# Two layer norms of a graph network: statistics and scaling folded into one pass per chunk

## The chip, the cores and the metric

The kernel runs on one core of one Trainium2 chip. The metric is the time on the device in microseconds, the median of several runs. The core has TensorE (PE in the profile, its weight loads PEld), VectorE (DVE), ScalarE (ACT), GpSimd (POOL) and SyncE (SP), which issues most of the DMAs.

## The reference

A graph of 12,500 nodes with 256 features and 200,000 edges passes two layers. Each layer's result is added to the features, and each sum goes through a layer norm without weights:

```python
def _layernorm(x, axis=-1, eps=1e-05):
    m = jnp.mean(x, axis=axis, keepdims=True)
    v = jnp.var(x, axis=axis, keepdims=True)
    return (x - m) / jnp.sqrt(v + eps)

    edge_index = jnp.stack([src, dst])
    x = _layernorm(x + _L0_gnn_ref(x, edge_index, edge_attr_18, ...), axis=-1)
    x = _layernorm(x + _L1_gnn_ref(x, edge_index, L1_gnn_W_r, ...), axis=-1)
    return x
```

The first layer is an attention over the edges of each node: its sums of weighted values are divided by the sums of the weights. The second projects the normed features to four numbers per node (the stalks, `x @ W_r + b_r`), adds differences of stalks over the edges into a flow, and gives `gelu(flow @ W_o + b_o)`. Only the ends of the layers and the two norms matter here.

## The kernel before

The program is a row of stages, each a block of its own with a barrier at its end: projection and counting, placing, sorting of the edges, attention (`attend`), the settle stage (`finish_attention`), the flow (`diffuse`) and the finish stage (`finish`). All 12,500 rows of 256 numbers stay in one tile, `all_sums` [128 partitions, 98 blocks, 272], 128 rows to a block. The first 256 columns of a block are the features, the other 16 the attention's denominators.

Settle and finish both work in 14 chunks (CHUNKS) of 7 blocks (CHUNK), in loops over two chunks (HALF rounds), with the first and the last rounds written out; `h` is the half of a double buffer. `move_chunks` (L1176) does the same for the DMAs of the sync queue, where the last chunk has 6 full blocks and one of 84 rows.

Class `Norm` (L1188) has the norm. `take` (L1210) makes the statistics of a chunk with seven bn_stats (the trace calls them BATCH_NORM_STATS2). `combine` (L1225 to L1234) works on the statistics of all 98 blocks at once, after the last chunk: eight small operations on VectorE, a Sqrt on ScalarE (`root`, L1238), a reciprocal. `apply` (L1243, L1245) then subtracts the mean and multiplies by the scale, a chunk at a time, from `all_sums` into the double buffer `normal`.

In settle, VectorE first turns the denominators into reciprocals (L1289, L1291). Then for each chunk it multiplies by them (L1300), takes the statistics of the chunk before (L1210), and adds x (L1306), which the sync queue has loaded (L1278). After `combine` it applies the norm chunk by chunk and adds the bias to the stalks of the chunk before (L1315). TensorE transposes the normed chunk (L1360) into PSUM, ScalarE copies it to `normalT` (L1341) and writes the normed chunk back to `all_sums` (L1343), and TensorE multiplies `normalT` with the weight of 4 columns (L1368). Transposes and stalk matmuls of a chunk follow each other on TensorE: a chunk's matmuls come before the transposes of the next. One DMA at the end (L1283) stores all stalks, and the next stage gathers from them.

In finish, VectorE lends a chunk's flow to a tile (L1644), TensorE transposes it (L1697), ScalarE copies it to `flowT` (L1679), TensorE widens it by W_o (L1703), ScalarE makes the Gelu into `bent` (L1684), VectorE adds it to `all_sums` (L1659) and takes the statistics of the chunk before. After `combine`, VectorE applies the norm and the sync queue stores each chunk from `normal` to the output (L1626); the chunk after next waits for that store, since it has the same half of the buffer.

Engines wait through semaphores with fixed counts. Within an engine everything runs in the order of the program; so the order in which each engine's function calls its parts is the schedule.

## Time and profile before

| | us |
|---|---|
| median of 3 runs | 8101.79 |
| lowest, highest | 8097.73, 8103.48 |
| the profiled execution | 8129.19 |
| span of its trace | 8127.5 |
| settle, first row to the first row of the next stage | 5529.15 to 5780.34 |
| finish, first row to the end | 7981.16 to 8127.5 |

The profile shows one execution, with times from the span's start. A line of the timeline has the start, the duration, the engine, the line, the operation with output and input, how many instructions it groups, and in brackets the idle time of the engine ahead of it and what ended it. The duration of a group of n instructions goes from the first start to the last end; two instructions of one engine can overlap by about 0.1 us. In the chain of work that ended last, a line has start, duration, engine or DMA, tile and line.

### The profile page before, as it was taken

How to read it: one execution, taken by the hardware profiler on the slowest of the kernel's cores; microseconds unless marked ns; L12 is line 12 of the kernel's file. 1: busy time of each engine (PE TensorE's matmuls, PEld its weight loads, DVE VectorE, ACT ScalarE, POOL GpSimd, SP SyncE). 2: the span in 40 equal slices, each digit the busy share in tenths (PEclk: the TensorE clock that was granted, in tenths of full speed). 3: DMA queues.
4: the chain of work that ended last, by engine and by line, in shares of the span. 5: the costliest groups of instructions: out<-in, count | busy, mean ns of one | idle time of the engine just before them, and what ended most of it. 6: DMA issues, size and time to landing. Idle time of an engine off the chain costs nothing. (4 is left out here: it accounts for less than half of the span.)

```text
span 8127.5 us, 189912 instructions
## 1 busy us (share of the span) xinstructions
PE 6545.1 (81%) x41984; PEld 4810.6 (59%) x41985; DVE 5869.3 (72%) x21098; ACT 4240.9 (52%) x12397; POOL 4980.8 (61%) x4940
## 2 busy tenths in 40 slices
PE   7857777776774999999999999984788888888884
PEld 3445555555553877777777777773444444444443
DVE  9957777777775888888888888877455555555557
ACT  2223333333332666666656665651577777777773
POOL 0047777777775656566656665650477777777771
PEclk9966666666666999999999999995788888888887
DMA  3330000000001655555655555572311111111112
GB/s 96 110 137 19 19 19 19 19 19 19 19 19 49 168 162 163 159 166 164 166 157 161 163 165 162 162 150 68 11 14 14 14 14 14 14 14 14 14 14 65
DMA packets 653241, 633.15 MB, mean 78 GB/s; under 512 B 186600, under 2 KB 568143, under 8 KB 653008
## 3 DMA queue, kind: packets, MB, share of 16 engines
q0 software_dynamic: 211328, 358.86, 18.7%
q1 hardware_dynamic: 413456, 246.43, 11.2%
q10 hardware_dynamic: 28224, 25.70, 0.9%
q14 instruction: 202, 1.65, 0.1%
q8 instruction: 31, 0.51, 0.0%
HBM read 540.28 MB, written 90.16 MB: 78 GB/s over the span
## 5 line engine op out<-in xcount | busy, mean ns | idle before, releaser
L799 POOL DMA_INDIRECT attend_kv<-kv_dram,attend_rec x1680 | 1737.6, 1034 | 1192.3 <-PE attend_sum_ps L1082 687.4
L1448 POOL DMA_INDIRECT diffuse_far<-stalks_dram,diffuse_rec x1680 | 1671.6, 995 | 803.2 <-issue 510.4
L591 POOL DMA_INDIRECT records_dram<-sort_rec,sort_row x1564 | 1568.0, 1003 | 524.2 <-issue 487.2
L1561 PE MATMUL diffuse_flow_ps<-diffuse_placed,diffuse_dst_hot 128*128 128x392 f32 x3360 | 1661.7, 611 | 216.0 <-DVE diffuse_placed L1524 215.4
L1082 PE MATMUL attend_sum_ps<-attend_kv,attend_hot 128*128 128x272 f32 x3360 | 1144.2, 427 | 109.6 <-DVE attend_kv L932 94.3
L577 ACT ACTIVATE sort_table<-sort_table_ps 128x98 f32<-128x98 f32 x1568 | 396.6, 253 | 1457.5 <-PE sort_table_ps L558 1398.3
L547 PE MATMUL sort_other_ps<-all_ident,sort_src_f 128*128 128x128 f32 x1568 | 668.3, 426 | 589.5 <-DVE sort_junk_r L506 580.3
L561 PE MATMUL sort_first_ps<-sort_table,sort_hot_pT 128*128 128x98 f32 x3136 | 1045.6, 433 | 0.0
L1524 DVE SCALAR_TENSOR_TENSOR diffuse_placed<-all_row,diffuse_of,diffuse_differs 128x392 f32<-128x392 f32 x1680 | 1010.3, 623 | 0.4 <-PE diffuse_flow_ps L1561 0.3
L953 DVE TENSOR_TENSOR all_sums<-all_sums,attend_sum_ps 128x272 f32 x1680 | 727.6, 433 | 263.5 <-PE attend_sum_ps L1082 236.5
L561 PEld LDWEIGHTS sort_first_ps<-sort_table,sort_hot_pT 128*128 128x128 f32 x3136 | 792.7, 310 | 85.0 <-ACT sort_hot_pT L579 0.3
L547 PEld LDWEIGHTS sort_other_ps<-all_ident,sort_src_f 128*128 128x128 f32 x1568 | 304.6, 194 | 766.8 <-DVE sort_junk_r L506 723.0
L1561 PEld LDWEIGHTS diffuse_flow_ps<-diffuse_placed,diffuse_dst_hot 128*128 128x128 f32 x3360 | 576.8, 215 | 240.9 <-DVE diffuse_placed L1524 219.9
L1082 PEld LDWEIGHTS attend_sum_ps<-attend_kv,attend_hot 128*128 128x128 f32 x3360 | 529.8, 199 | 167.7 <-issue 106.1
L1075 PE MATMUL attend_qk_ps<-attend_q,attend_hotT 128*128 128x128 f32 x3360 | 609.2, 278 | 0.0
L820 ACT ACTIVATE attend_hot<-all_row,attend_rec 128x128 f32<-128x128 f32 x1680 | 534.1, 390 | 142.2 <-PE attend_sum_ps L1082 142.2
L506 DVE SCALAR_TENSOR_TENSOR sort_junk_r<-sort_other_ps,sort_src_f,sorting_after 128x128 bf16<-128x128 f32 x1568 | 542.4, 346 | 64.7 <-PE sort_other_ps L547 51.4
L932 DVE TENSOR_TENSOR attend_kv<-attend_kv 128x512 f32<-128x512 f32 x840 | 572.4, 682 | 0.0
L1075 PEld LDWEIGHTS attend_qk_ps<-attend_q,attend_hotT 128*128 128x128 f32 x3360 | 525.1, 196 | 71.4 <-issue 4.8
L1505 DVE TENSOR_TENSOR diffuse_differs<-diffuse_far,diffuse_near 128x32 f32<-128x32 f32 x210 | 42.5, 202 | 705.5 <-DMA diffuse_far<-stalks_dram,diffuse_rec 705.5
L1570 PEld LDWEIGHTS diffuse_near_ps<-diffuse_stalk_parts,diffuse_hotT 128*128 128x128 bf16 x1680 | 193.2, 115 | 604.1 <-issue 556.5
L1074 PE MATMUL attend_qk_ps<-attend_rpe,attend_recT 114*128 114x256 bf16 x1680 | 470.2, 280 | 97.0 <-ACT attend_hotT L828 95.5
(237 smaller groups left out, 14363.7 us busy)
## 6 DMA issues: line engine op xcount, KB each, us to landing
attend_q<-queries_dram SPq DMA_DIRECT2D x1680, 64.0 KB
attend_kv<-kv_dram,attend_rec POOLq DMA_INDIRECT x1680
diffuse_far<-stalks_dram,diffuse_rec POOLq DMA_INDIRECT x1680
records_dram<-project_blank SPq DMA_DIRECT2D x30, 868.0 KB, 22.1
attend_rec<-records_dram SPq DMA_DIRECT2D x210, 124.0 KB
diffuse_rec<-records_dram SPq DMA_DIRECT2D x210, 124.0 KB
records_dram<-sort_rec,sort_row POOLq DMA_INDIRECT x1564
kv_dram<-project_kv ACTq DMA_DIRECT2D x98, 192.0 KB, 2.2
```

What stands on the lines that cost most here:

```text
L506: nc.vector.scalar_tensor_tensor(junk_r[:, j], other_ps[j % 2][:, :], src_f[:, h, j:j + 1], c["after"][:, :], ALU.is_equal, ALU.mult, accu ...
L547: nc.tensor.transpose(other_ps[j % 2][:, :], src_f[:, h, j:j + 1].to_broadcast([P, P]), c["ident"][:, :]).then_inc(turned, 1)
L561: nc.tensor.matmul(first_ps[j % 2][:, :], hot_pT[:, j % 2], table[:, j % 2], start=True, stop=True).then_inc(looked_up, 1)
L591: nc.gpsimd.indirect_dma_start(rec_dram[:, :], bass.IndirectOffsetOnAxis(ap=row[0:parts, h, j:j + 1], axis=0), rec[0:parts, h, j], None).t ...
L799: nc.gpsimd.indirect_dma_start(kv[:, turn.slot, t, 0:DH + DIM], None, kv_dram[:, :], bass.IndirectOffsetOnAxis(ap=rec[:, turn.slot, t, DST ...
L932: nc.vector.tensor_tensor(values, values, pair[:, :, DH + DIM:].unsqueeze(3).to_broadcast([P, 2, H, DV]), ALU.mult).then_inc(weighted, 1)
L953: nc.vector.tensor_tensor(into, into, sum_ps[t % 2][:, 0:SUM], ALU.add).then_inc(tile_added, 1)
L1075: last = nc.tensor.matmul(qk_ps[u % 2][:, w, 0:DH], hotT[:, turn.slot, t], q[:, t], start=False, stop=True)
L1082: nc.tensor.matmul(sum_ps[t % 2][:, 0:SUM], hot[:, s.slot, t], kv[:, s.slot, t, DH:], start=True, stop=True).then_inc(tile_summed, 1)
L1448: nc.gpsimd.indirect_dma_start(far[:, turn.slot, t], None, stalks_dram[:, :], bass.IndirectOffsetOnAxis(ap=rec[:, turn.slot, t, DST:DST + ...
L1524: nc.vector.scalar_tensor_tensor(placed[:, t], spread(c["row"][:, 0:NB], STALK), of[:, turn.slot, t:t + 1], over(differs[:, turn.slot, t], ...
L1561: nc.tensor.matmul(flow_ps[:, :, :], dst_hot[:, turn.slot, t], placed[:, t], start=False, stop=False).then_inc(tile_into, 1)
```

## The change

Both norm stages keep what they compute and change how they get to it.

- Statistics are merged per chunk: `merge` makes mean and variance of a block with bn_aggr, `guard` adds the epsilon, `root` takes the Sqrt, `invert` the reciprocal, and `centre` makes the shift, minus mean times scale. `combine` is gone.
- Scaling goes to ScalarE: `apply` is one activation (Identity) per block of 256 columns, with scale and bias from a column each, in place in `all_sums`. The double buffer `normal` is gone, and so is the copy back; TensorE and the output DMA read `all_sums`.
- In settle the chunks pass through all steps in one loop: VectorE's statistics lag one chunk, its reciprocal and shift two, its add to the stalks five. ScalarE scales chunk g - 1 and copies the transposes of g - 2 in a step. TensorE transposes chunk g ahead of the matmuls of g - 1.
- The stalks are stored in 14 pieces. They stand behind the x loads in the sync queue.
- In finish the Sqrt is taken for batches of 5, 5 and 4 chunks, and from chunk 7 on ScalarE scales one finished chunk after each Gelu chunk. Seven are left for the end. On TensorE and ScalarE the transpose of chunk g + 1 goes ahead of chunk g's widening.
- All loops of the two stages are written out, with constant addresses.

```diff
 def chunk_rows(sums, g):
-    return sums[:, bass.ds(g * CHUNK, CHUNK), 0:DIM]
+    return sums[:, g * CHUNK:(g + 1) * CHUNK, 0:DIM]
...
-def move_chunks(engine, move):
+def move_chunks(move):
+    for g in range(CHUNKS - 1):
+        move(g, 0, CHUNK, P)
+    move(CHUNKS - 1, 0, WHOLE, P)
+    move(CHUNKS - 1, WHOLE, 1, NLAST)
...
 class Norm:
-        self.normal = k.sb("normal", [P, 2, CHUNK, DIM])
...
-    def combine(self, dve):
...
-        v.tensor_tensor(self.within[:, :], self.within[:, :], self.between[:, :], ALU.add).then_inc(self.guarded, 1)
-        dve.wait_ge(self.rooted, 1)
-        then(v.reciprocal(self.scale[:, :], self.between[:, :]))
...
-    def apply(self, dve, sums, g, h):
...
+    def take(self, dve, sums, g):
+        dve.wait_ge(self.rows_ready, g + 1)
+        for b in range(g * CHUNK, (g + 1) * CHUNK):
+            self.nc.vector.bn_stats(self.all_stats[:, b, :], sums[:, b, 0:DIM]).then_inc(self.stats_ready, 1)
+
+    def merge(self, dve, g):
+        dve.wait_ge(self.stats_ready, CHUNK * (g + 1))
+        for b in range(g * CHUNK, (g + 1) * CHUNK):
+            self.nc.vector.bn_aggr(self.moments[:, b, :], self.all_stats[:, b, :]).then_inc(self.merged, 1)
+
+    def guard(self, dve, g):
+        mine = slice(g * CHUNK, (g + 1) * CHUNK)
+        dve.wait_ge(self.merged, CHUNK * (g + 1))
+        self.nc.vector.tensor_scalar(self.guarded_var[:, mine], self.moments[:, mine, 1], NORM_EPS, None, ALU.add).then_inc(self.guarded, 1)
+
+    def root(self, act, first, last):
+        mine = slice(first * CHUNK, last * CHUNK)
+        act.wait_ge(self.guarded, last)
+        self.nc.scalar.activation(self.deviation[:, mine], self.guarded_var[:, mine], ACT.Sqrt).then_inc(self.rooted, last - first)
+
+    def invert(self, dve, g):
+        mine = slice(g * CHUNK, (g + 1) * CHUNK)
+        dve.wait_ge(self.rooted, g + 1)
+        self.nc.vector.reciprocal(self.scale[:, mine], self.deviation[:, mine]).then_inc(self.inverted, 1)
+
+    def centre(self, dve, g):
+        mine = slice(g * CHUNK, (g + 1) * CHUNK)
+        dve.wait_ge(self.inverted, g + 1)
+        self.nc.vector.scalar_tensor_tensor(self.shift[:, mine], self.moments[:, mine, 0], -1.0, self.scale[:, mine], ALU.mult, ALU.mult).then_inc(self.scales_ready, 1)
+
+    def apply(self, act, sums, g):
+        act.wait_ge(self.scales_ready, g + 1)
+        for b in range(g * CHUNK, (g + 1) * CHUNK):
+            self.nc.scalar.activation(sums[:, b, 0:DIM], sums[:, b, 0:DIM], ACT.Identity, bias=self.shift[:, b:b + 1], scale=self.scale[:, b:b + 1]).then_inc(self.normalised, 1)
...
 def finish_attention(nc, k, c, x, sums, W_r, b_r, stalk, stalks_dram):
-            sp.wait_ge(stalk_ready, CHUNKS)
-            sp.dma_start(stalks_dram.rearrange("(b p) s -> p b s", p=P), stalk[:, :, :]).then_inc(stalks_out, 16)
+            for g in range(CHUNKS):
+                sp.wait_ge(stalk_ready, g + 1)
+                sp.dma_start(stalks_dram[g * CHUNK * P:(g + 1) * CHUNK * P, :].rearrange("(b p) s -> p b s", p=P),
+                             stalk[:, g * CHUNK:(g + 1) * CHUNK, :]).then_inc(stalks_out, 16)
...
+            for g in range(CHUNKS + 5):
+                if 0 <= g - 2 < CHUNKS:
+                    norm.invert(dve, g - 2)
+                if g < CHUNKS:
+                    divide(g)
+                if 0 <= g - 2 < CHUNKS:
+                    norm.centre(dve, g - 2)
+                if 0 <= g - 1 < CHUNKS:
+                    norm.take(dve, sums, g - 1)
+                if g < CHUNKS:
+                    add_x(g)
+                if 0 <= g - 1 < CHUNKS:
+                    norm.merge(dve, g - 1)
+                    norm.guard(dve, g - 1)
+                if 0 <= g - 5 < CHUNKS:
+                    add_bias(g - 5)
...
         def _(act):
+            for g in range(CHUNKS + 2):
+                if g < CHUNKS:
+                    norm.root(act, g, g + 1)
+                if 0 <= g - 1 < CHUNKS:
+                    norm.apply(act, sums, g - 1)
+                if g >= 2:
+                    copy_turned(g - 2)
...
         def _(pe):
+            for g in range(CHUNKS + 1):
+                if g < CHUNKS:
+                    turn(g)
+                if g:
+                    make_stalks(g - 1)
...
 def finish(nc, k, c, sums, flow, W_o, b_o, out):
+    BATCHES = [(0, 5), (5, 10), (10, CHUNKS)]
...
+            for g in range(CHUNKS):
+                if g + 1 < CHUNKS:
+                    lend(g + 1)
+                add_bent(g)
+                if g:
+                    norm.take(dve, sums, g - 1)
+                    norm.merge(dve, g - 1)
+                    norm.guard(dve, g - 1)
+                for first, last in BATCHES:
+                    if g == last + 1:
+                        for done in range(first, last):
+                            norm.invert(dve, done)
+                        for done in range(first, last):
+                            norm.centre(dve, done)
...
+            copy_turned(0)
+            scaled = 0
+            for g in range(CHUNKS):
+                if g + 1 < CHUNKS:
+                    copy_turned(g + 1)
+                bend(g)
+                for first, last in BATCHES:
+                    if g == last:
+                        norm.root(act, first, last)
+                if g >= BATCHES[0][1] + 2:
+                    norm.apply(act, sums, scaled)
+                    scaled += 1
+            first, last = BATCHES[-1]
+            norm.root(act, first, last)
+            for done in range(scaled, CHUNKS):
+                norm.apply(act, sums, done)
```

What stands in a row on the engines, at three places. First VectorE in the settle stage, the last chunk of the first phase, its last statistics and the begin of `combine` before:

```order
L1300 TENSOR_TENSOR all_sums<-all_sums,settle_inverse 128x7x256 [waits settle_rows_ready]
L1210 BN_STATS settle_all_stats<-all_sums 128x6 x7
L1306 TENSOR_TENSOR all_sums<-all_sums,settle_xs 128x7x256 [waits settle_x_in1,settle_mixed]
L1210 BN_STATS settle_all_stats<-all_sums 128x6 [waits settle_rows_ready]
L1210 BN_STATS settle_all_stats<-all_sums 128x6 x6
L1225 TENSOR_TENSOR settle_mean<-settle_all_stats 128x98 [waits settle_stats_ready]
```

and one chunk in the middle of settle's only loop now (`settle_moments` has mean and variance, `settle_deviation` the square root):

```order
L1228 RECIPROCAL settle_scale<-settle_deviation 128x7 [waits settle_rooted]
L1289 TENSOR_TENSOR all_sums<-all_sums,settle_inverse 128x7x256
L1233 SCALAR_TENSOR_TENSOR settle_shift<-settle_moments,settle_scale 128x7 [waits settle_inverted]
L1207 BN_STATS settle_all_stats<-all_sums 128x6 [waits settle_rows_ready]
L1207 BN_STATS settle_all_stats<-all_sums 128x6 x6
L1295 TENSOR_TENSOR all_sums<-all_sums,settle_xs 128x7x256 [waits settle_x_in0,settle_mixed]
L1212 BN_AGGR settle_moments<-settle_all_stats 128x2 [waits settle_stats_ready]
L1212 BN_AGGR settle_moments<-settle_all_stats 128x2 x6
L1217 TENSOR_SCALAR settle_guarded_var<-settle_moments 128x7 [waits settle_merged]
```

The reciprocal and the shift, seven BN_AGGR and the guard have come into each chunk; the reciprocal at its head waits for a Sqrt.

Second, ScalarE in the settle stage before, the Sqrt and the first chunk of the second phase:

```order
L1238 ACT_TABLE_LOAD
L1238 ACTIVATE settle_between<-settle_within 128x98 [waits settle_guarded]
L1341 ACTIVATE settle_normalT<-settle_normalT_ps 128x512 [waits settle_turned] x3
L1341 ACTIVATE settle_normalT<-settle_normalT_ps 128x256 [waits settle_turned]
L1343 ACTIVATE all_sums<-settle_normal 128x7x256 [waits settle_normalised]
```

and now, one chunk of the loop:

```order
L1223 ACTIVATE settle_deviation<-settle_guarded_var 128x7 [waits settle_guarded]
L1238 ACTIVATE all_sums<-all_sums,settle_shift,settle_scale 128x256 [waits settle_scales_ready]
L1238 ACTIVATE all_sums<-all_sums,settle_shift,settle_scale 128x256 x6
L1324 ACTIVATE settle_normalT<-settle_normalT_ps 128x512 [waits settle_turned,settle_stalked]
L1324 ACTIVATE settle_normalT<-settle_normalT_ps 128x512 [waits settle_turned] x2
L1324 ACTIVATE settle_normalT<-settle_normalT_ps 128x256 [waits settle_turned]
```

The copy back of 7x256 has become seven scalings, which stand ahead of the copies of the chunk before, and each chunk has its Sqrt.

Third, ScalarE in the finish stage before, the last chunk and the Sqrt:

```order
L1684 ACTIVATE finish_bent<-finish_wide_ps 128x512 [waits finish_widened]
L1683 REGISTER_ALU
L1684 ACTIVATE finish_bent<-finish_wide_ps 128x256 [waits finish_widened]
L63 REGISTER_ALU
L63 COMPARE_AND_BRANCH
L1238 ACT_TABLE_LOAD
L1238 ACTIVATE finish_between<-finish_within 128x98 [waits finish_guarded]
```

and now, around the second of the three Sqrts:

```order
L1671 ACTIVATE finish_bent<-finish_wide_ps 128x512 [waits finish_widened,finish_rows_ready]
L1671 ACTIVATE finish_bent<-finish_wide_ps 128x512 [waits finish_widened] x2
L1671 ACTIVATE finish_bent<-finish_wide_ps 128x256 [waits finish_widened]
L1223 ACT_TABLE_LOAD [waits finish_guarded]
L1223 ACTIVATE finish_deviation<-finish_guarded_var 128x35
L1238 ACTIVATE all_sums<-all_sums,finish_shift,finish_scale 128x256 [waits finish_scales_ready]
L1238 ACTIVATE all_sums<-all_sums,finish_shift,finish_scale 128x256 x6
L1665 ACTIVATE finish_flowT<-finish_flowT_ps 128x128 [waits finish_widened,finish_turned]
L1671 ACT_TABLE_LOAD [waits finish_widened]
L1671 ACTIVATE finish_bent<-finish_wide_ps 128x512 [waits finish_rows_ready]
L1671 ACTIVATE finish_bent<-finish_wide_ps 128x512 [waits finish_widened] x2
L1671 ACTIVATE finish_bent<-finish_wide_ps 128x256 [waits finish_widened]
```

Table loads stand ahead of the Sqrt and of the Gelus that follow; the load ahead of the Sqrt has the wait for the guard, where before it had none and the Sqrt itself waited. A chunk's scalings stand between the Sqrt and the next Gelus.

## Rows read from the trace of the kernel before

**Rows 1.** Timeline of settle, VectorE: start us, us, engine, line, operation [idle before].

```profile
5530.16 9.95 DVE L1291 RECIPROCAL settle_inverse<-settle_inverse 128x1568 f32<-128x1568 f32 x1
...
5550.78 2.02 DVE L1300 TENSOR_TENSOR all_sums<-all_sums,settle_inverse  x1 [0.28 <-DVE all_sums L1306]
5552.73 2.38 DVE L1210 BATCH_NORM_STATS2 settle_all_stats<-all_sums  x7
...
5615.53 2.02 DVE L1300 TENSOR_TENSOR all_sums<-all_sums,settle_inverse 128x1792 f32<-128x1792 f32 x1
...
5621.81 2.02 DVE L1300 TENSOR_TENSOR all_sums<-all_sums,settle_inverse 128x1792 f32<-128x1792 f32 x1
```

**Rows 2.** The same view at the border between statistics and scaling.

```profile
5633.24 0.77 DVE L1234 RECIPROCAL settle_scale<-settle_between 128x98 f32<-128x98 f32 x1 [0.35 <-ACT settle_between L1238]
```

**Rows 3.** The same view of the scaling chunks: TensorE, ScalarE, VectorE.

```profile
5638.27 3.17 PE L1360 MATMUL settle_normalT_ps<-all_ident,settle_normal 128*128 128x128 f32 x14 [110.69 <-DVE settle_normal L1245]
...
5647.03 5.97 PE L1368 MATMUL settle_stalk_ps<-settle_weight,settle_normalT 128*128 128x4 f32 x28
...
5652.87 3.23 PE L1360 MATMUL settle_normalT_ps<-all_ident,settle_normal 128*128 128x128 f32 x14
5653.54 0.19 DVE L1315 TENSOR_TENSOR all_stalk<-settle_stalk_ps,settle_bias 128x28 f32 x1 [4.45 <-PE settle_stalk_ps L1368]
...
5702.73 3.19 PE L1368 MATMUL settle_stalk_ps<-settle_weight,settle_normalT 128*128 128x4 f32 x28
...
5743.70 0.19 DVE L1315 TENSOR_TENSOR all_stalk<-settle_stalk_ps,settle_bias 128x28 f32<-128x28 f32 x1 [8.56 <-PE settle_stalk_ps L1368]
```

**Rows 4.** Stretch, us; PE, PEld, DVE, ACT, POOL busy; granted clock; DMA share; GB/s.

```profile
5640.00:5650.00 10.00, 10.00 (x64) 10.00 (x63) 6.32 (x5) 6.71 (x9) 0.00 (x0) 0.67 0.00 0
5650.00:5660.00 10.00, 10.00 (x49) 10.00 (x49) 4.24 (x3) 3.65 (x5) 0.00 (x0) 0.50 0.01 2
8000.00:8060.00 60.00, 41.88 (x177) 31.62 (x175) 57.67 (x118) 29.02 (x60) 0.00 (x0) 0.95 0.00 0
```

**Rows 5.** The stalk store: DMA view and timeline, 5743 to 5781.

```profile
DMA packets 12561, 0.21 MB, mean 5 GB/s; under 512 B 12560, under 2 KB 12560, under 8 KB 12560
...
stalks_dram<-all_stalk SPq DMA_DIRECT2D x1, 196.0 KB, 35.5
...
5780.34 0.17 DVE L1486 MEMSET diffuse_zero_mat<- 128x128 f32 x1 [36.45 <-PEq L1269]
```

**Rows 6.** Finish: timeline, then chain of work that ended last, then a last stretch.

```profile
7991.24 0.60 ACT L1684 ACTIVATE finish_bent<-finish_wide_ps 128x512 f32<-128x512 f32 x1 [0.86 <-PE finish_wide_ps L1703]
...
7994.84 2.03 DVE L1659 TENSOR_TENSOR all_sums<-all_sums,finish_bent 128x1792 f32<-128x1792 f32 x1 [11.40 <-ACT finish_bent L1684]
...
8052.90 1.28 ACT L1238 ACT_TABLE_LOAD   x1
...
7999.29 2.02 DVE all_sums L1659
...
8066.96 4.09 DMA out_dram<-finish_normal
...
8120.74 2.03 DVE finish_normal L1245
...
8124.70:8125.70 1.00, 0.00 (x0) 0.00 (x0) 0.00 (x0) 0.00 (x0) 0.00 (x0) 0.50 1.02 348
```

**Rows 7.** Small VectorE operations at the start of diffusion, timeline.

```profile
5782.44 0.17 DVE L1511 TENSOR_SCALAR diffuse_dst_at<-diffuse_rec 128x8 int32<-128x8 int32 x1
...
5782.52 0.17 DVE L1512 TENSOR_SCALAR diffuse_dst_of<-diffuse_rec 128x8 int32<-128x8 int32 x1
```

**Rows 8.** ScalarE with and without a column operand: finish copy, and L1460.

```profile
7988.80 0.28 ACT L1679 ACTIVATE finish_flowT<-finish_flowT_ps 128x128 f32<-128x128 f32 x1 [28.62 <-PE finish_flowT_ps L1697]
...
L1460 ACT ACTIVATE diffuse_hot<-all_row,diffuse_rec x1680: 385/389/401, 5782.4 to 7950.5; 128x128 bf16<-128x128 f32 x187
...
5785.87 2.43 ACT L1469 ACTIVATE diffuse_dst_hot<-all_row,diffuse_at 128x128 f32<-128x128 f32 x8
```

More of the change, by code:

```diff
@@ L1370, in _, with turn @@
-            rounds(pe, HALF, body)
+            def turn(g):
+                for u, (j, n) in enumerate(PAIRS):
+                    pe.wait_ge(norm.normalised, CHUNK * g + j + n)
+                    need(pe, turned_copied, 4 * (g - 1) + u + 1)
+                    for t in range(n):
+                        for a in range(2):
+                            last = nc.tensor.transpose(normalT_ps[u][:, t, a * P:(a + 1) * P], sums[:, g * CHUNK + j + t, a * P:(a + 1) * P], c["ident"][:, :])
+                    last.then_inc(turned, 1)
@@ L1639, in _, with lend @@
             dve.wait_ge(cleared, 3)
[L1641 removed]
+            def lend(g):
                 need(dve, turned, g - 1)
[L1644 to L1659 removed]
@@ L1660, in _ @@
[L1660 to L1670 removed]
+                nc.vector.tensor_scalar(flow_at[:, g % 2, :, 0:STALK], flow[:, g * CHUNK:(g + 1) * CHUNK, :], 1.0, None, ALU.mult).then_inc(flow_copied, 1)
@@ L1672, in _ @@
+            norm.take(dve, sums, CHUNKS - 1)
+            norm.merge(dve, CHUNKS - 1)
+            norm.guard(dve, CHUNKS - 1)
+            first, last = BATCHES[-1]
+            for done in range(first, last):
+                norm.invert(dve, done)
+            for done in range(first, last):
+                norm.centre(dve, done)
         @block.scalar
         def _(act):
[L1674 to L1684 removed]
@@ L1685, in _, with copy_turned, bend @@
-            rounds(act, HALF, body)
-            norm.root(act)
+            def copy_turned(g):
+                act.wait_ge(turned, g + 1)
+                need(act, widened, 4 * (g - 1))
+                nc.scalar.activation(flowT[:, g % 2], flowT_ps[g % 2][:, :], ACT.Copy).then_inc(turned_copied, 1)
+            def bend(g):
+                need(act, norm.rows_ready, g - 1)
+                for u, (j, n) in enumerate(PAIRS):
+                    act.wait_ge(widened, 4 * g + u + 1)
+                    nc.scalar.activation(bent[:, g % 2, j:j + n], wide_ps[u][:, 0:n], ACT.Gelu).then_inc(bent_ready, 1)
```

222 lines of the change are left out of this document (63 added, 159 removed).

## The prediction

> **What bounds the kernel now.** The views were read in this order: the page for the shape of the whole, the timeline of the two norm stages, the table of stretches for the granted clock, and the chain of work that ended last for the end. The long stages (sorting, attention, diffusion) fill the span outside two stretches: the settle stage from 5529.2 to 5780.3 and the finish stage from 7981.2 to the span's end at 8127.5 (their rows follow in the next two paragraphs). The change touches these alone, 251.1 + 146.3 = 397.4 us. Both end in a barrier, so a microsecond off a stage's end is a microsecond off the kernel.
>
> Settle has four parts. (a) 11.0 us of reciprocals on VectorE, up to 5540.2 [rows 1]. (b) 14 chunks in which VectorE alone works: divide, seven bn_stats, add x, with 0.28 us of idle time at the head of a chunk in the loop (5550.78), and 6.28 us long in the chunks written out behind it (5615.53 to 5621.81), until 5630.5 [rows 1]. (c) The border: statistics combined, one Sqrt and one reciprocal of 0.77 us, to 5634.0 [rows 2]. (d) 14 chunks of subtract and multiply on VectorE, transposes, copies and stalk matmuls. Here VectorE idles (4.45 us before the second L1315 row, [rows 3]) and TensorE never does: its busy time is all of every stretch read. Its granted clock moves between 0.50, which is the level of 1.2 GHz, and 0.67, a mixture with 2.4 GHz [rows 4], and the same 28 records of stalk matmuls take 5.97 or 3.19 us [rows 3]. The 14 chunks from 5638.27 to the last stalk row at 5743.70 give 7.53 us each [rows 3]. (e) One store of the stalks, 98 x 128 = 12,544 pieces of 16 bytes (12,561 packets in the stretch), holds everything: it landed 35.5 us after its issue, and the next work stands at 5780.34 [rows 5], 36.5 us behind the last stalk row.
>
> Finish has the preparation to the first add at 7994.84, 14 chunks bounded by VectorE (add 2.0, seven bn_stats 2.4, lend 0.2; 4.45 us from the first add to the second at 7999.29) to the border at 8059.3, and 14 chunks of subtract and multiply with a store each; every second one waits for the store that must free its buffer (4.09 us in the chain) [rows 6].
>
> **Settle, part by part.** Phase (d) is folded into phase (b). VectorE loses 28 passes of 2.03 us and gets, per chunk, seven bn_aggr, a guard add, a reciprocal and a shift, all on 2 to 7 columns. None of these stands in the trace. The nearest rows are VectorE's 128x8 operations: 0.17 us each, 0.08 from start to start when nothing is waited for [rows 7]. bn_aggr may cost as much as bn_stats (2.37 / 7 = 0.34 us from start to start, [rows 1]). I take 0.09, since it reads 6 numbers and not 256, and keep 0.34 as the other bound; below 0.08 no row goes.
> A chunk then takes 6.28 (written out, the loop's idle 0.28 us gone, [rows 1]) + 7 x 0.09 = 0.63 + guard 0.20 + the trip to ScalarE's Sqrt and back, 0.30 + reciprocal and shift 0.22 + add_bias not hidden in the trip 0.05 = 7.7 us. The trip is the new wait: the reciprocal at the head of an iteration waits for the Sqrt of statistics finished at the end of the one before, and divide, bn_stats and add x are queued behind it. At the border VectorE's reciprocal waited 0.35 us for the Sqrt of 98 columns [rows 2], so the trip stays small if ScalarE is free.
> ScalarE per chunk: the copies, three of 512 columns at 0.60 [rows 6] and one of 256, 2.1 in all, the Sqrt 0.2, and seven scalings of 256 columns that take bias and scale from a column. A 128-column activation without a column operand takes 0.28, with one 0.39, and 2.43 / 8 = 0.30 from start to start [rows 8]; 128 more columns add 0.11, a third of 0.60 - 0.28. One column operand gives 0.41 from start to start, a second at the same price 0.51, so a chunk is 2.9 to 3.6; I take 3.5, nearer the second since both are there. ScalarE has 5.8 of 7.7 us and hides.
> TensorE needs 7.53 us a chunk with the clock as mixed as now, 3.23 + 5.97 - 0.35 = 8.85 at 1.2 GHz throughout [rows 3]. Against 7.7 this is a tie. It lags in the slow pairs and catches up; ScalarE needs turned(K) only some 4 us later, which swallows about four slow chunks. I charge 2 us.
> End of settle: 5540.2 + first chunk 4.1 + second 7.1 + 12 x 7.7 = 92.4 + statistics of the last 3.7 = 5647.5. Behind it: Sqrt 0.3, scaling of chunk 12 3.5, copies of 11 2.1, scaling of 13 3.5 on ScalarE, while TensorE does one transposing of 3.2, stalks 11, transposing 13, stalks 12 and 13. With the fast clock the last stalk matmul ends 20 us behind, with the slow one 29; I take 24.5. Stalk add 0.2.
> The store is cut in 14 pieces of 896 packets. 13 of them run under the loop: the queue holds them behind the x loads, which end with the twelfth chunk, and then some nine go at once, 9 x 2.5 = 23 us, before 5660. The last has 35.5 / 14 = 2.5 us of packets and an allowance for landing: the last output store, packets and landing together, ended within 4.7 us of its data being ready [rows 6], and has 2.6 us of packets. I take 6 us in all. Next stage 0.8 later. Sum: 5647.5 + 24.5 + 0.2 + 6 + 0.8 + 2 = 5681 against 5780.3, **99 us gained**, of it 30 from the store and 69 from the folding.
>
> **Finish, part by part.** VectorE per chunk: 4.45 in the chunks written out [rows 6] + 0.63 + 0.2 = 5.3 us. In place of 28 passes (57 us) ScalarE scales 14 chunks at 3.5 = 49 us, seven beside the loop and seven behind it. But ScalarE also makes the Gelus for VectorE (2.0 + 0.2 us a chunk): from chunk 7 on it has 5.7 us, more than VectorE's 5.3. And Sqrt and Gelu are in different tables. Before, the Sqrt's load of 1.28 us ran at 8052.9, 8.8 us ahead of its use [rows 6]; in the change the load itself carries the wait for the guard (the order rows of finish, above), so it stands on the path, and a Gelu load follows. At chunk 5 VectorE's next add waits for load 1.3, Sqrt 0.2, flowT 0.3, load 1.3, Gelus 1.9, together 5.1 us; at chunk 10 also for a scaling, 8.6 us; at the end for load and Sqrt, 1.5 us.
> Walk: first add 7995.1 (+0.3 for the second turn ahead of the first widening); guard of chunk 4 at 7997.1 + 5 x 5.3 = 8023.6; next add 8028.7; batch of ten small operations 1.0; iterations 6 and 7 end at 8034.9 and 8040.2; then ScalarE's pace of 5.7 to 8056.9 (iteration 10); +8.5 = 8065.4; iterations 11 (with a batch), 12, 13 to 8082.5; last statistics 8085.7; load, Sqrt, reciprocals, shift 8087.8; seven scalings 24.5 to 8112.3; the last store as now, 8127.5 - (8120.74 + 2.03) = 4.7 [rows 6]. End 8117.0, **10.5 us gained**. Stores cost 2.7 us at the 348 GB/s seen at the end [rows 6], under the 3.5 us scaling. With 2.9 us a scaling chunk the gain is 16; with bn_aggr at 0.34 it is about -8 (1.75 more in each chunk before the seventh and at the end, 1.3 in the others, where ScalarE's pace covered a part).
> Of what a load costs beyond its own 1.28 us the trace has one row: behind the first Gelu load the activation started 0.86 us later, put down to TensorE [rows 6]; I take nothing beyond the 1.28. The Trainium skill ("ScalarE: Activation LUTs", What ACT_TABLE_LOAD costs) counts a switch as 1.28 us of load, as here, and 1.38 of drain, which no row here shows; by the page the five loads on the path would cost 7 us more, and the finish stage would gain 3.6.
>
> **Sum.** 99 + 10.5 = 109.5 us. The profiled execution took 8129.2 us (span 8127.5), the median of the runs 8101.8; the missing 27 us are spread over a program of 8 ms, so the gain carries over as it is: 8101.8 - 109.5 = **7992 us**.
>
> **Rivals.**
> 1. TensorE becomes settle's bound: with some idle time the clock stays at 1.2 GHz, as in every second stretch of [rows 4], and a chunk takes 8.85 to 9.2 instead of 7.7. For: the stalk matmuls move only 4 columns, and full business did not hold 2.4 GHz. Against: in finish TensorE was busy 42 of 60 us and had 0.95 [rows 4]. Price 13 x 1.3 = 17 us, and 4 in the tail: 8013 us.
> 2. bn_aggr at bn_stats' price, or the small dependent operations dearer than their neighbours: settle + 14 x 1.75 = 24, finish + 18: 8034 us.
> 3. ScalarE stands still behind a table load: the gap of 0.86 us behind the Gelu load [rows 6] was the load's and not TensorE's. Five loads on the path, 4.3 us: 7996 us. By the page named above it would be 7999 us.
> 4. Slower than before: bn_aggr as an iterated operation, like the reciprocal, whose columns cost (9.95 - 0.77) / (1568 - 98) = 6.2 ns each [rows 1, 2], against 1 for the add. 196 stand on VectorE's path, so it turns at 0.09 + 109.5 / 196 = 0.65 us each; at 0.8, 8131 us. Against: 6 inputs at even 6.2 ns are 0.04 us more.
> 5. The change does not do what it says: ScalarE or the ring of lags holds VectorE so that scaling still follows the statistics. Only the cut store remains: 8072 us.
>
> **How the numbers follow.** Forecast (7965 to 8005) 0.58, rival 1 0.16, rival 2 0.12, rival 3 0.07, rival 4 0.03, rival 5 0.04. The low end adds cheap scalings (6), the fast clock in the tail (5), bn_aggr and trips at the lower bound and a store that lands at once (15). The high end takes in rivals 1 to 3: 8040. A measurement of this kernel can tell about 0.2% (16 us): faster 0.95, the same 0.02, slower 0.03.
>
> **What would show it.** Right: settle from its first row to the next stage in 145 to 160 us, with reciprocals at the iteration's head every 7.7 us; one bn_aggr 0.17 us long, seven in 0.7; the last stalk store landing in under 7 us; gaps of 5 and 8.5 us on VectorE before two adds in finish, each behind a Gelu load; scalings 0.5 us apart; no idle time of TensorE waiting on ScalarE in the tail but much in the loop if the clock is high. Wrong: a period of 8.9 with TensorE busy throughout (rival 1), seven bn_aggr in over 2 us (rivals 2, 4), VectorE idle at L1228 for more than 1 us a chunk (rival 5), more than 1 us between a table load's end and its activation (rival 3).

## The result, and the profile after

The changed kernel takes 8047.13 us (median of 4 runs, 8037.91 to 8062.65), the kernel before 8100.19 us (4 runs): a ratio of 0.9936, interval 0.9919 to 0.9953. It is faster by 53 us, well under 1%, where 109.5 us were forecast, and lies outside the range of 7965 to 8040. The profiled execution took 8037.91 us (span 8036.2).

The two traces, cut at the first VectorE row of each stage (before: 5529.15, 5780.34, 7981.16 and the span's end at 8127.5; after: 5499.60, 5648.37, 7844.25 and 8036.2), give three lengths each, and these tell more than the medians do:

| stage, us | before | after | forecast | measured |
|---|---|---|---|---|
| settle | 251.2 | 148.8 | 99 gained | 102.4 gained |
| diffusion, not touched | 2200.8 | 2195.9 | 0 | 4.9 less |
| finish | 146.3 | 192.0 | 10.5 gained | 45.6 lost |

102.4 - 45.6 = 56.8 us, and the medians differ by 53. (Settle starts 29.6 us earlier in the second trace, behind stages that the change does not touch. It is no gain: the profiled execution of before took 29 us more than its median, that of after 9 us less, and in experiment 3, whose settle stage is the old one, settle starts at 5504.0.) So settle went nearly as forecast, and finish, the shorter stage, gave back almost half of it.

**Settle.** Timeline of the changed kernel, VectorE and then ScalarE, one chunk in the loop (start us, us, engine, line, operation, idle before and its releaser):

```profile
5551.21 0.20 DVE L1228 RECIPROCAL settle_scale<-settle_deviation 128x7 f32<-128x7 f32 x1 [0.19 <-ACT settle_deviation L1223]
5551.33 1.97 DVE L1289 TENSOR_TENSOR all_sums<-all_sums,settle_inverse 128x1792 f32<-128x1792 f32 x1
...
5555.59 2.00 DVE L1295 TENSOR_TENSOR all_sums<-all_sums,settle_xs 128x1792 f32<-128x1792 f32 x1
5557.52 0.57 DVE L1212 BATCH_NORM_AGGREGATE settle_moments<-settle_all_stats 128x2 f32<-128x6 f32 x7
5558.12 0.17 DVE L1217 TENSOR_SCALAR settle_guarded_var<-settle_moments 128x7 f32<-128x7 f32 x1
...
5558.57 0.20 DVE L1228 RECIPROCAL settle_scale<-settle_deviation 128x7 f32<-128x7 f32 x1 [0.19 <-ACT settle_deviation L1223]
```

```profile
5550.97 0.21 ACT L1223 ACTIVATE settle_deviation<-settle_guarded_var 128x7 f32<-128x7 f32 x1 [1.99 <-DVE settle_guarded_var L1217]
5551.09 3.54 ACT L1238 ACTIVATE all_sums<-all_sums,settle_shift,settle_scale 128x256 f32<-128x256 f32 x7
```

The period is 7.36 us (5551.21 to 5558.57) where the 14 chunks of [rows 1] had 6.28 and those of [rows 3] 7.53 on top. Seven bn_aggr take 0.57, the trip to the Sqrt leaves VectorE idle for 0.19, seven scalings with two column operands take 3.54. ScalarE waits 2 us a chunk for VectorE, so VectorE sets the period, as forecast. But TensorE does not keep up. It waits for the last time at 5547.89; from there on it is never idle, and nine chunks of transposes and stalk matmuls take it 7.81 us each (5547.89 to 5618.20), so it falls back. The two transposes, and the stretch between (columns as in [rows 4]):

```profile
5547.89 3.22 PE L1343 MATMUL settle_normalT_ps<-all_ident,all_sums 128*128 128x128 f32 x14 [1.09 <-ACT settle_normalT L1324]
...
5618.20 3.23 PE L1343 MATMUL settle_normalT_ps<-all_ident,all_sums 128*128 128x128 f32 x14
```

```profile
5548.00:5613.40 65.40, 65.40 (x356) 65.40 (x356) 63.30 (x188) 47.46 (x108) 0.00 (x0) 0.58 0.57 101
```

The end of the stage, VectorE's bias additions:

```profile
5613.37 0.17 DVE L1217 TENSOR_SCALAR settle_guarded_var<-settle_moments 128x7 f32<-128x7 f32 x1
...
5644.68 0.19 DVE L1299 TENSOR_TENSOR all_stalk<-settle_stalk_ps,settle_bias 128x28 f32<-128x28 f32 x1 [5.45 <-PE settle_stalk_ps L1352]
5648.37 0.17 DVE L1474 MEMSET diffuse_zero_mat<- 128x128 f32 x1 [3.50 <-PEq L1261]
```

31 us pass from the last guard to the last addition, and TensorE is busy in all of them: at that guard (chunk 13) it is still at the stalk matmuls of chunk 9. Then 3.5 us idle stand where [rows 5] has 36.45.

**Finish.** Two turns of the loop, all engines:

```profile
7868.43 2.38 DVE L1207 BATCH_NORM_STATS2 finish_all_stats<-all_sums 128x6 f32<-128x256 f32 x7
7870.84 0.57 DVE L1212 BATCH_NORM_AGGREGATE finish_moments<-finish_all_stats 128x2 f32<-128x6 f32 x7
7871.45 0.17 DVE L1217 TENSOR_SCALAR finish_guarded_var<-finish_moments 128x7 f32<-128x7 f32 x1
7871.53 0.17 DVE L1631 TENSOR_SCALAR finish_flows<-all_flow 128x28 f32<-128x28 f32 x1
...
7871.76 0.47 PE L1696 MATMUL finish_flowT_ps<-all_ident,finish_flows 128*128 128x128 f32 x1 [5.78 <-DVE finish_flows L1631]
...
7872.03 4.64 PE L1703 MATMUL finish_wide_ps<-finish_weight,finish_flowT 128*128 128x256 f32 x14
...
7876.28 0.87 ACT L1671 ACTIVATE finish_bent<-finish_wide_ps 128x512 f32<-128x512 f32 x2 [0.27 <-PE finish_wide_ps L1703]
7877.18 2.02 DVE L1635 TENSOR_TENSOR all_sums<-all_sums,finish_bent 128x1792 f32<-128x1792 f32 x1 [5.48 <-ACT finish_bent L1671]
7879.12 2.38 DVE L1207 BATCH_NORM_STATS2 finish_all_stats<-all_sums 128x6 f32<-128x256 f32 x7
...
7882.23 0.17 DVE L1631 TENSOR_SCALAR finish_flows<-all_flow 128x28 f32<-128x28 f32 x1
...
7882.45 0.47 PE L1696 MATMUL finish_flowT_ps<-all_ident,finish_flows 128*128 128x128 f32 x1 [5.78 <-DVE finish_flows L1631]
```

Read it as one chain. VectorE lends a chunk (7871.53), at once TensorE, idle for 5.78 us, transposes it and widens the chunk before, ScalarE makes the Gelus, VectorE adds (7877.18), takes the statistics of an earlier chunk and only then lends the next (7882.23). VectorE waits 5.5 us for ScalarE, TensorE 5.8 us for VectorE, and each is done before the other begins. A period is 10.7 us here and 12 where the widening is at the lower clock; [rows 6] had 4.45. Four periods in a row (from the additions at 7866.49, 7877.18, 7887.65 and 7899.64) are the widening inside them, 4.64, 4.42, 5.99 and 5.13 us, and 6.0 to 6.1 us more. The idle time of VectorE ahead of the 14 additions, in the changed kernel (12.2 of it ahead of the first addition) and in the kernel before:

```profile
L1635 DVE TENSOR_TENSOR all_sums<-all_sums,finish_bent x14: 2024/2025/2026, 7858.8 to 7998.1; 128x1792 f32<-128x1792 f32 x14
its engine sat idle before it (us, times) until:
  ACT finish_bent L1671: 85.5, 13
```

```profile
L1659 DVE TENSOR_TENSOR all_sums<-all_sums,finish_bent x14: 2005/2008/2026, 7994.8 to 8054.8; 128x1792 f32 x10, 128x1792 f32<-128x1792 f32 x4
...
its engine sat idle before it (us, times) until:
  ACT finish_bent L1684: 11.4, 1
```

**The first theory, the ring.** Chunk g+1's lend stands at the head of VectorE's iteration g, behind the addition and the statistics of iteration g-1. On TensorE the transposing of g+1 stands ahead of the widening of g, so this widening waits for that lend. Lend g+1, transposing g+1, widening g, Gelu g, addition g, statistics, lend g+2: everything is in series. In the kernel before, the same lend stood directly behind an addition with the statistics beside the TensorE work, and the widening of g waited for the lend of g alone. Three rivals: the loads of the function tables, the lower granted clock, and ScalarE's scalings between the Gelus.

### The profile page after: what moved, and what is told of

Its sections match the earlier page's. It is cut to its first block and busy times, and to the rows that moved or that the text cites. A ratio compares the mean times of both kernels' runs of the same rounds, so it can differ in the third digit from the quotient of the medians.

```text
span 8036.2 us, 189494 instructions
## 1 busy us (share of the span) xinstructions
PE 6522.8 (81%) x41984; PEld 4798.7 (60%) x41985; DVE 5771.1 (72%) x21304; ACT 4318.9 (54%) x12598; POOL 4979.9 (62%) x4940
## 5 line engine op out<-in xcount | busy, mean ns | idle before, releaser
L1549 PE MATMUL diffuse_flow_ps<-diffuse_placed,diffuse_dst_hot 128*128 128x392 f32 x3360 | 1642.5, 605 | 229.2 <-DVE diffuse_placed L1512 228.8
## 6 DMA issues: line engine op xcount, KB each, us to landing
kv_dram<-project_kv ACTq DMA_DIRECT2D x98, 192.0 KB, 2.2
```

Source lines behind the costliest of these rows:

```text
L1549: nc.tensor.matmul(flow_ps[:, :, :], dst_hot[:, turn.slot, t], placed[:, t], start=False, stop=False).then_inc(tile_into, 1)
```

## The experiments

The kernel before was timed again in each group of runs (8093.25 us with experiments 1 to 4, 8114.73 with 5 to 7, which ran on another chip of the same type); ratios are against these. Where experiments are compared with each other it is by the length of a stage in the traces, since the stages ahead of settle differ by up to some 13 us between the experiments' executions (settle starts between 5499.6 and 5512.3 in the traces of the changed kernels). A stage's length varies too: the new settle code took 148.8 to 154.0 us in six traces, and the finish code of experiment 1 took 133.4 us there and 131.6 in experiment 5. "Kernel 1" below is the kernel of experiment 1, and so on.

**1. The ring opened on VectorE.** Base: the changed kernel.

```diff
             lend(0)
+            lend(1)
             for g in range(CHUNKS):
-                if g + 1 < CHUNKS:
-                    lend(g + 1)
+                if g + 2 < CHUNKS:
+                    lend(g + 2)
                 add_bent(g)
```

> The changed kernel with one thing moved in the finish stage: VectorE lends chunk g + 2 at the head of iteration g, not g + 1. Theory (the ring): in the changed kernel TensorE's turn of chunk g + 1 stands ahead of the widening of chunk g, and waits for a lend that VectorE makes only after the statistics of the iteration before; so widening, Gelus and the add follow the statistics instead of lying beside them, and VectorE idles 5.3 to 6.8 us a chunk. With the lend one iteration earlier the ring is open: VectorE's idle time ahead of the add falls under 1 us in chunks 1 to 5, the period from 10.7 to 5.3 us there and 5.7 from chunk 8 on, the finish stage from 192 to 136 us, the kernel to 7991 us. Rival (TensorE's clock): the stage is long since its granted clock is 0.66 to 0.83 and the widening takes 4.4 to 6.0 us instead of 3.3; then the move of the lend changes the period by less than 2 us and the kernel stays above 8020. Rival (table loads and dear scalings): the idle time stays and moves behind the Sqrts, finish stays above 170 us.

Measured: 7988.85 us (7986.07 to 7995.37), ratio 0.9864 (interval 0.9847 to 0.988), where 7991 was expected. Finish takes 133.4 us, 58.6 less than in the changed kernel and 12.9 less than before. VectorE's additions, lends and a root in this kernel:

```profile
7889.22 0.18 DVE L1631 TENSOR_SCALAR finish_flows<-all_flow 128x28 f32<-128x28 f32 x1
7889.31 2.02 DVE L1635 TENSOR_TENSOR all_sums<-all_sums,finish_bent 128x1792 f32<-128x1792 f32 x1
...
7894.35 0.17 DVE L1631 TENSOR_SCALAR finish_flows<-all_flow 128x28 f32<-128x28 f32 x1
...
7895.00 2.03 DVE L1635 TENSOR_TENSOR all_sums<-all_sums,finish_bent 128x1792 f32<-128x1792 f32 x1 [0.48 <-ACT finish_bent L1672]
...
7900.21 1.28 ACT L1223 ACT_TABLE_LOAD   x1 [5.25 <-DVE finish_guarded_var L1217]
```

The lend stands where it stood, directly ahead of an addition, but it is that of the chunk after next, and nothing that the addition needs waits for it. Periods of 5.1 and 5.7 us replace 10.7 to 12. The table loads, the scalings and their order are untouched, so the first and the third rival fall. The clock is no cause by itself: nothing was done to it, and it rose when the ring was open. From the first addition to the first change of table, in the changed kernel and in kernel 1 (granted clock 0.73 and 0.88, columns as in [rows 4]):

```profile
7858.80:7916.00 57.20, 26.30 (x75) 19.99 (x75) 27.78 (x87) 11.83 (x25) 0.00 (x0) 0.73 0.00 1
```

```profile
7870.20:7905.00 34.80, 23.95 (x92) 18.70 (x91) 27.68 (x87) 16.12 (x34) 0.00 (x0) 0.88 0.00 1
```

But it has a part in the price. In the ring each widening is on the chain: it took 4.4 to 6.1 us there, and takes 3.19 in kernel 1 when the clock is at its upper level. Over the eight periods that no table load lengthens (widenings of 41.6 us in all, 25.5 at 3.19 each) this is an estimated 16 of the 58.6 us. In kernel 1 slow widenings (4.8 us, at 7889.67) lengthen a period from 5.1 to 5.7 only.

**2 and 3. One stage changed alone.** The settle stage of the change with the finish stage of before, and the reverse; the edit is the half of the change that touches the stage.

> The settle stage of the change with the finish stage of the kernel before. Theory: the settle stage does what was forecast, 149 us instead of 251, and all that the change lost lies in finish: 8100 - 102 = 7998 us. Rival: a part of the settle stage's gain is given back in the stages behind it (the flow stage starts earlier or colder): over 8010 us.

Measured: 7995.58 us, ratio 0.9869 (0.9852 to 0.9885), as expected; settle 149.4, finish 146.0 us.

> The settle stage of the kernel before with the finish stage of the change. Theory: the finish stage of the change costs 192 us instead of 146: 8100 + 46 = 8146 us. Rival (the finish stage's length is a matter of this one execution's clock): within 15 us of 8100.

Measured: 8138.2 us, ratio 1.0049 (1.0033 to 1.0066), 45 us over the kernel before of the same group, where 46 were expected; settle 247.1, finish 192.8 us. The halves do not touch each other: in these traces a stage has the same length within 1 us (and 4 for the old settle) whichever its neighbour is. The finish half alone is a loss.

**4. The ring opened on TensorE.** Base: the changed kernel; the lend stays one chunk ahead.

```diff
-            turn(0)
             for g in range(CHUNKS):
-                if g + 1 < CHUNKS:
-                    turn(g + 1)
+                turn(g)
                 widen(g)
```

(ScalarE's `copy_turned` moves in the same way.)

> The changed kernel with the old order on two engines in finish: TensorE turns chunk g right ahead of its own widening, ScalarE copies it right ahead of its own Gelus; VectorE is as in the change. Theory (the ring): the lend of g + 1 and the widening of g no longer depend on each other, so chunks 1 to 5 take 5.3 us; from chunk 7 on ScalarE's seven scalings (3.5 us) stand between the Gelus of g and the copy of g + 1, and TensorE's widening waits for that copy, so a chunk takes 3.5 + 0.3 + 3.9 = 7.7 us: finish 152 us, the kernel 8007 us. Rival (clock): no change from the changed kernel, above 8030.

Measured: 8011.19 us, ratio 0.989 (0.9873 to 0.9906); finish 161.3 us, 30.6 less than in the changed kernel, where 40 less were expected. The first half of the loop shows the theory again: additions 5.1 us apart (from 7874.90 to 7890.27 there are three such periods). The second half shows what the change had the transposing ahead for:

```profile
7917.93 3.54 ACT L1238 ACTIVATE all_sums<-all_sums,finish_shift,finish_scale 128x256 f32<-128x256 f32 x7
...
7921.36 0.26 ACT L1665 ACTIVATE finish_flowT<-finish_flowT_ps 128x128 f32<-128x128 f32 x1
...
7921.68 4.97 PE L1701 MATMUL finish_wide_ps<-finish_weight,finish_flowT 128*128 128x256 f32 x14 [4.01 <-ACT finish_flowT L1665]
```

The copy of the transposed flow now stands behind the seven scalings, TensorE waits 4 us for it, and the period is 9 to 10 us, where 7.7 was expected: another ring, through ScalarE. The expected sum took 3.9 us for the widening and the Gelus; the widening alone took 4.97 here. Transposing ahead is right; it needs the lend ahead of it by the same step.

**5. The price of the cut store.** Base: kernel 1. Settle's stalks are stored by one transfer at the end again.

```diff
-            for g in range(CHUNKS):
-                sp.wait_ge(stalk_ready, g + 1)
-                sp.dma_start(stalks_dram[g * CHUNK * P:(g + 1) * CHUNK * P, :]...
+            sp.wait_ge(stalk_ready, CHUNKS)
+            sp.dma_start(stalks_dram.rearrange("(b p) s -> p b s", p=P), stalk[:, :, :])...
```

> Base: the kernel with the flow rows lent two chunks ahead (7988.9 us). One part undone: the first norm stage stores its stalks in one transfer at its end, as the kernel before did, not chunk by chunk. The stage's end then waits for all 12,544 short pieces. Theory (the cut store is worth what the one store took behind the last bias addition): the landing of 35.5 us in the trace of the kernel before stands in the place of the 4.1 us that the last part takes now (5657.04 to 5661.19 in the trace of the base), so +31 us: 8020. Rival A: the next stage's own loads start at the same time and hide most of it, +0 to 10: 7989 to 7999. Rival B: the many pieces of one store cost more than of 14, since they also meet nothing else: more than +40, over 8030.

Measured: 8021.25 us (8011.24 to 8024.31), ratio 0.9883 (0.9866 to 0.9899). The measures of the price differ. The medians give 32 us, but from two chips; the ratios give 15, since the two kernels before differ by 21; the stages' lengths give 34 (188.0 us of settle and not 154.0). The wait for the store itself, ahead of the next stage's first row, is 38.5 us longer than kernel 1's 3.96, while the rest of the stage was 4.4 us shorter in this execution:

```profile
5694.80 0.17 DVE L1472 MEMSET diffuse_zero_mat<- 128x128 f32 x1 [42.41 <-PEq L1261]
```

Its 12,560 packets landed after 41.9 us, 6.4 later than the same transfer in [rows 5]. So the cut store saves some 32 to 38 us, a little more than the theory's 31, and the next stage's loads do not hide it.

**6. The roots a chunk later.** Base: kernel 1. The idle time of 5.25 us ahead of the table load in the rows of kernel 1 is ScalarE waiting for statistics that VectorE takes only behind the addition that ScalarE has just fed. Three places move by a chunk, in this order: VectorE's reciprocals and shifts, ScalarE's root, and the chunk at which its scalings begin.

```diff
-                    if g == last + 1:
+                    if g == last + 2:
...
-                    if g == last:
+                    if g == last + 1:
...
-                if g >= BATCHES[0][1] + 2:
+                if g >= BATCHES[0][1] + 3:
```

> Base: the kernel with the flow rows lent two chunks ahead (7988.9 us). In the last norm stage the first two square roots stand one chunk later on ScalarE, and the reciprocals one chunk later on VectorE, so that ScalarE does not wait for the statistics of the chunk just added (5.25 and 5.24 us idle ahead of the two table loads in the trace of the base). Theory (the stall is what the switch of batch costs, the table loads little): both stalls go from the path, the two additions behind them (idle 4.88 and 8.31 us) wait for 1 to 3 us each, 8 to 10 us gained; one chunk's 7 scalings (3.5 us) move into the tail: net 5 to 7 us gained, 7982 to 7984. Rival: the loads of the function tables themselves are the stall (2.6 us for each switch there and back, and what ScalarE did not get done): the time stays within 2 us of the base or rises by the 3.5 us of the tail, 7988 to 7993.

Measured: 7980.32 us (7970.33 to 7988.47), ratio 0.9832 (0.9816 to 0.9849); finish 125.3 us, 8.1 less than in kernel 1, where 5 to 7 were expected (6.3 less than the same finish code in experiment 5). The wait was the greater part of the stall, and not the two loads beside it, which are still there: VectorE has no idle time ahead of the addition behind the first switch, and 3.17 us behind the second. The two additions in kernel 1, and the second in this kernel:

```profile
7905.10 2.03 DVE L1635 TENSOR_TENSOR all_sums<-all_sums,finish_bent 128x1792 f32<-128x1792 f32 x1 [4.88 <-ACT finish_bent L1672]
...
7940.28 2.03 DVE L1635 TENSOR_TENSOR all_sums<-all_sums,finish_bent 128x1792 f32<-128x1792 f32 x1 [8.31 <-ACT finish_bent L1672]
```

```profile
7939.51 2.02 DVE L1635 TENSOR_TENSOR all_sums<-all_sums,finish_bent 128x1792 f32<-128x1792 f32 x1 [3.17 <-ACT finish_bent L1672]
```

**7. The tail shared.** Base: kernel 6. Behind the last Gelu eight chunks are still to be scaled, VectorE idles and ScalarE works through them. VectorE takes chunks 8, 9, 12 and 13, ScalarE scales two of its own ahead of the last root, and the stores stand in the order in which the chunks come ready.

```diff
+    def apply_on_vector(self, dve, sums, g):
+        dve.wait_ge(self.scales_ready, g + 1)
+        for b in range(g * CHUNK, (g + 1) * CHUNK):
+            self.nc.vector.tensor_scalar(sums[:, b, 0:DIM], sums[:, b, 0:DIM], self.scale[:, b:b + 1], self.shift[:, b:b + 1], ALU.mult, ALU.add).then_inc(self.normalised_too, 1)
...
-            norm.root(act, first, last)
-            for done in range(scaled, CHUNKS):
-                norm.apply(act, sums, done)
+            norm.apply(act, sums, 6)
+            norm.apply(act, sums, 7)
+            norm.root(act, first, last)
+            norm.apply(act, sums, 10)
+            norm.apply(act, sums, 11)
```

> Base: the kernel whose first two square roots stand a chunk late. Behind the last chunk VectorE, idle there, scales four of the eight chunks that are left (one instruction with two column operands for each block), ScalarE the other four, two of these ahead of the last square root; the stores stand in the order in which the chunks come ready. Counted from the end of the last Gelu, T (about 7942 by the base's rows less the two stalls): statistics until T + 8.3, root and scales until T + 10.6, ScalarE's last chunk ready at T + 18 to 20.3, its store 4.1 us: the end at T + 22 to 25, 7964 to 7968, if 256 columns take VectorE 0.3 us each; at 0.5 us the end is 3 us later, 7967 to 7971. Rival: the output transfers bound the tail. Eight chunks at 2.6 us each (348 GB/s, 917 KB) from T + 3.5 end at T + 26 or later: 7969 to 7975. Rival that shows no gain: the two engines' accesses to the same rows' buffer slow each other, 7980 or more.

Measured: 7973.22 us (7963.53 to 7978.46), ratio 0.9827 (0.9811 to 0.9844); finish 114.6 us, 10.7 less than kernel 6. VectorE's part cost what was expected (0.32 us a block), but the end came later than the 22 to 25 us behind the last Gelu. Its two groups of scalings, and ScalarE's, from the timeline:

```profile
7945.37 4.61 DVE L1239 TENSOR_SCALAR all_sums<-all_sums,finish_scale,finish_shift 128x256 f32<-128x256 f32 x14
...
7950.50 4.61 DVE L1239 TENSOR_SCALAR all_sums<-all_sums,finish_scale,finish_shift 128x256 f32<-128x256 f32 x14
```

```profile
7947.49 1.28 ACT L1224 ACT_TABLE_LOAD   x1
7948.78 0.23 ACT L1224 ACTIVATE finish_deviation<-finish_guarded_var 128x28 f32<-128x28 f32 x1
7950.35 6.99 ACT L1244 ACTIVATE all_sums<-all_sums,finish_shift,finish_scale 128x256 f32<-128x256 f32 x14 [1.34 <-DVE finish_shift L1234]
```

And the table of stretches of the same kernel (columns as in [rows 4]):

```profile
7937.00:7947.00 10.00, 0.00 (x0) 0.00 (x0) 9.86 (x42) 9.95 (x21) 0.00 (x0) 0.50 0.62 211
7947.00:7957.00 10.00, 0.00 (x0) 0.00 (x0) 8.11 (x32) 8.63 (x17) 0.00 (x0) 0.50 0.95 311
7957.00:7968.00 11.00, 0.00 (x0) 0.00 (x0) 0.00 (x0) 0.34 (x1) 0.00 (x0) 0.50 0.97 317
```

The last Gelu ends at T = 7936.6 and all rows are scaled at T + 20.8, half a microsecond behind the plan, but the span ends at T + 31.6: the DMA engines are busy for 0.95 and 0.97 of the last 21 us. So the rival that named the output transfers holds for this stretch, at 311 to 317 GB/s and not at its 348. This is the fastest kernel of the study, 1.7% under the kernel before; its interval overlaps that of kernel 6, and only the stages' lengths tell the two apart.

## Why the prediction was right or wrong

**The step that failed** is in the walk through finish: its head, "first add 7995.1 (+0.3 for the second turn ahead of the first widening)", and its period, "4.45 in the chunks written out + 0.63 + 0.2 = 5.3 us". It paid for the turned order once, for the first chunk. But that order adds a wait to every chunk: the widening of g behind the transposing of g+1, which waits for lend g+1. And the sum of the period added 0.63 + 0.2 us of new work to a period of before in which the statistics lay beside TensorE's work, though the change had moved them behind the addition, onto the chain. The runs showed a ring with periods of mostly 10.5 to 12.5 us, and of 5.1 to 5.8 outside the changes of table once experiment 1 opened it. The walk in its own three pieces:

| finish, us | forecast | changed kernel | kernel 1 |
|---|---|---|---|
| stage start to first addition | 13.9 | 14.5 | 14.4 |
| first to last addition | 82.1 | 139.4 | 80.9 |
| last addition to the end | 39.8 | 38.1 | 38.1 |
| sum | 135.8 | 192.0 | 133.4 |

The forecast is that of kernel 1 within 3 us, so the ring accounts for the miss: 192.0 - 135.8 = 56.2 us, less the 3 that settle gave more, is 53, and 7992 + 53 = 8045, 2 us under the measured time. (One step of the walk is added up wrong, without effect: three chunks at 5.7 us from 8040.2 end at 8057.3 and not at 8056.9.) That the statistics' place alone, without a lend two ahead, would have shrunk the ring (by some 3 us a chunk, if they are taken beside the widening again) is argued from the rows and was not tried.

**Settle** was right in its sum (151.9 us forecast, 148.8 to 154.0 in the six traces) and in the split, but partly by luck. 32.9 us of the 102.4 are the store (36.45 less 3.50; forecast 30; the lengths in experiment 5 give 34), 69.5 the folding (forecast 69). Inside, two errors met: the period was 7.36 and not 7.7 us, which with the 2 us charged for TensorE's lag made 6.5 too many (last guard 113.8 us behind the stage's start, forecast 118.3); the tail was 31 and not 24.5 us. The forecast let TensorE begin the tail with one transposing, then the stalks of chunk 11. It was further behind: the rest of the stalks of 9, the transposing of 11 and the stalks of 10 came first, 11.4 us up to 5624.72, and what the forecast had counted took the 20 us of its fast case. So the lag charged at 2 us was the term too small. From the last addition to the next stage 3.5 us passed, not 6 and 0.8.

**The stalls of the switches** were right once the ring was gone: VectorE idle for 4.88 and 8.31 us ahead of the two additions in kernel 1, forecast 5.1 and 8.6. In the changed kernel the idle time ahead of the same two additions (7921.53 and 7981.35) is 5.50 and 8.32 us. The first is no more than in other turns of the ring: there the Sqrt and its loads ran beside the widening.

**The rivals.** 1 (TensorE bounds settle, a chunk in 8.85 to 9.2 us) did not hold as priced: TensorE took 7.81 us a chunk and VectorE did not wait for it in the loop. But it was the bound of the tail, and in kernel 1, at a granted clock of 0.57, VectorE waited 1.68 us for it at 5613.04, ahead of the last guard. 2 and 4 (dear bn_aggr) fell: 0.57 us for seven; that the measured time lies nearest to rival 2's 8034 is chance. 5 (scaling still follows the statistics) fell in settle; its kind of cause, a ring of lags that holds VectorE, is what struck in finish, where no rival had it. 3 (a pause behind a table load) fell, in the changed kernel:

```profile
7916.03 1.28 ACT L1223 ACT_TABLE_LOAD   x1 [5.25 <-DVE finish_guarded_var L1217]
7917.32 0.23 ACT L1223 ACTIVATE finish_deviation<-finish_guarded_var 128x35 f32<-128x35 f32 x1
...
7918.36 1.28 ACT L1671 ACT_TABLE_LOAD   x1 [0.64 <-PE finish_wide_ps L1703]
7919.65 1.85 ACT L1671 ACTIVATE finish_bent<-finish_wide_ps 128x512 f32<-128x512 f32 x4
```

The activation follows its load within 0.01 us, both times. In kernel 7's rows a load also begins 0.01 us behind the scalings (7937.05 + 10.43 = 7947.48, and 7947.49). The Trainium skill ("ScalarE: Activation LUTs", What ACT_TABLE_LOAD costs) counts 1.38 us of drain beside the load's 1.28. The trace agrees with the load and shows no drain on either side of it, so here a change of table costs 1.28 us; the rest of the stall in kernel 1 was the wait ahead of it.

## What to carry to other kernels

When an order changes on two engines at once, walk one whole turn of every ring (who lends to whom, how many chunks ahead) instead of adding new work to an old period: a producer that runs a chunk ahead on one engine needs its own supplier to run ahead by one more. Two engines that wait for each other in turn, 5.5 and 5.8 us in a period of 10.7, were the mark of such a ring, and the cure was to lend one chunk earlier. And look at what an engine waits for ahead of a table load: here the wait for statistics taken behind the work just fed was 5.25 us and the load 1.28, and moving the waiter a chunk back took most of it away.

## What the runs showed of the hardware

- bn_aggr on 6 numbers per partition: seven in 0.57 us (kernel after, L1212; 152 ns is the mean of one), so 0.07 apart from start to start.
- The 14 matmuls of a widening, 256 columns each, took 3.19 us at a granted clock of 1.00 (kernel 1, 7911.25) and 6.08 at 0.50 (kernel after, 7961.28).
- A ScalarE activation of 256 columns with bias and scale both from a column took 585 ns at the median, 3.54 us for seven, 0.49 from start to start. The same work as one VectorE instruction with two column operands (kernel 7) took 407 ns at the median, 0.32 from start to start (4.61 us for 14).
- Table loads took 1.28 us, with 0.01 us ahead of one and behind each (kernels after and 7).
- A store of 12,560 packets, nearly all of 16 bytes, landed after 35.5 us in the kernel before, 35.0 in experiment 3 and 41.9 in experiment 5; a piece of 14 KB landed in 3.0 (kernel after).
- The output transfers of kernel 7 ran at 311 to 317 GB/s over 21 us, with the 16 DMA engines 95 to 97% busy; the 348 of [rows 6] was a single microsecond.
